# Rows 16 apart as one joint visit of 32-row matmuls, and both layer-0 stages in a row

**Profile.** How to read it: one execution, slowest core, us unless ns; L and a number is a source line. 1 busy time by engine, 2 the same in 40 slices (tenths; PEclk the granted TensorE clock), 3 DMA queues, 4 the chain that set the end, 5 groups by cost and what they waited for, 6 DMA issues and landing times.

```text
span 1042.0 us, 16507 instructions
## 1 busy us (share of the span) xinstructions
PE 1034.3 (99%) x4804; PEld 346.2 (33%) x4804; DVE 949.2 (91%) x536; ACT 764.4 (73%) x1293; POOL 877.5 (84%) x211
## 2 busy tenths in 40 slices
PE   8999999999999999999999999999999999999998
PEld 3333333333333333333333333333333333333332
DVE  5899998999989989899898989999899998998986
ACT  1777768778687877878777787776877878787782
POOL 3997978789787896978969788797878979789695
PEclk9999999999999999999999999999999999999999
DMA  9999096591967839478385974928869196792500
GB/s 239 250 256 268 22 236 148 134 237 38 229 141 160 193 94 233 97 180 209 86 185 119 217 171 106 225 70 195 183 142 234 37 230 135 165 212 67 119 1 8
DMA packets 67440, 163.36 MB, mean 157 GB/s; under 512 B 27936, under 2 KB 28192, under 8 KB 67360
## 3 DMA queue, kind: packets, MB, share of 16 engines
q1 hardware_dynamic: 66304, 160.49, 66.2%
q10 hardware_dynamic: 1056, 1.84, 0.7%
HBM read 160.69 MB, written 9.96 MB: 164 GB/s over the span
## 4 chain that ended last, share of the span: by engine, by line
PE 98%; DVE 1%; DMA 1%; ACTq 0%; issue 0%; ACT 0%; DVEq 0%
PE acc L634 97%; PE acc L658 1%; DMA w0t_sb<-w0t 1%; PE xk L650 0%; DVE zv L431 0%; DVE zv L410 0%; PE xk L667 0%; ACTq L211 0%; DVE sums L374 0%; ACTq L591 0%; ACT act_sb L488 0%; ACTq L590 0%; ACTq L589 0%; DVE rows L380 0%; DVEq L424 0%
## 5 line engine op out<-in xcount | busy, mean ns | idle before, releaser
L345 POOL TENSOR_TENSOR zp<-x0rot,half 128x2048 f32<-128x2048 f32 x192 | 871.8, 4571 | 150.4 <-ACT half L503 134.4
L410 DVE TENSOR_TENSOR zv<-x0rot,xk 128x2048 f32<-128x2048 f32 (+1 forms) x410 | 883.0, 2202 | 73.9 <-ACT xk L503 56.3
L634 PE MATMUL acc<-zv,w_sb 128*64 128x512 f32 x3160 | 712.1, 593 | 0.6 <-DVE zv L410 0.6
L634 PEld LDWEIGHTS acc<-zv,w_sb 128*64 128x64 f32 x3160 | 226.0, 137 | 454.1 <-issue 397.7
L634 PE MATMUL acc<-zp,w_sb 128*64 128x512 f32 x1536 | 362.4, 592 | 0.0
L503 ACT COPY xk<-act_sb 32x512 f32<-32x512 f32 x504 | 292.7, 581 | 67.3 <-DVE zv L410 61.3
L503 ACT COPY half<-act_sb 32x512 f32<-32x512 f32 x504 | 310.6, 616 | 7.8 <-ACT act_sb L488 0.9
L488 ACT ACTIVATE act_sb<-acc 128x512 f32<-128x512 f32 x96 | 57.3, 597 | 179.2 <-PE acc L634 171.5
L634 PEld LDWEIGHTS acc<-zp,w_sb 128*64 128x64 f32 x1536 | 111.4, 137 | 218.2 <-issue 216.5
L532 ACT COPY xk<-half 128x512 f32<-128x512 f32 x126 | 69.8, 587 | 1.5
L374 DVE TENSOR_REDUCE sums<-act_sb 128x32 f32<-128x512 f32 x96 | 65.0, 678 | 5.5 <-ACT act_sb L488 5.5
(11 more groups left out here) (15 smaller groups left out, 11.4 us busy)
## 6 DMA issues: line engine op xcount, KB each, us to landing
x0rot<-x_twice SPq DMA_DIRECT2D x380, 256.0 KB, 7.9
x0rot<-x_twice SPq DMA_DIRECT2D x254, 128.0 KB, 8.4
x0rep<-xt SPq DMA_DIRECT2D x126, 128.0 KB, 2.8
x_twice<-xt SPq DMA_DIRECT2D x64, 128.0 KB, 10.2
out<-rows SPq DMA_DIRECT2D x124, 12.0 KB, 6.5
x0rot<-x_twice ACTq DMA_DIRECT2D x4, 256.0 KB, 9.4
w_sb<-w SPq DMA_DIRECT2D x2, 512.0 KB, 15.9
x0rep<-xt ACTq DMA_DIRECT2D x2, 128.0 KB, 2.7
```

What stands on the lines that cost most here:

```text
L345: i = nc.gpsimd.tensor_tensor(zp[:, zi], x0rot[:, slot, CH * c:CH * c + CH, :], half1[:, o % 2, :].unsqueeze(1).to_broadcast([128, CH, PAI ...
L410: i = nc.vector.tensor_tensor(zv[:, z % NZV, 0:na], x0rot[:, slot, a:a + na, :], xk[:, :].unsqueeze(1).to_broadcast([128, na, PAIRW]), ALU ...
L634: last = nc.tensor.matmul(acc[half_of(w, k)][K * blk:K * blk + K, :], lhsT, z[:, i, BLK * blk:BLK * blk + BLK], start=first, stop=end)
```

**Starting point.**

- median of three runs: 1044.38 us (1043.62 to 1044.87)
- the profiled execution: 1043.84 us, span 1042.0 us, granted TensorE clock 0.999 of full speed
- TensorE matmul: busy 1034.3 us, 99% of the span, 4804 records
- VectorE: 949.2 us, 91%
- GpSimd: 877.5 us, 84%
- ScalarE: 764.4 us, 73%
- DMA: 163.36 MB, mean 157 GB/s
- chain that ended last: TensorE 98%, VectorE 1%, DMA 1%

**Task.**

```python
x0 = embeddings
xk = x0
outs = []
for W in (W0, W1, W2):
    xk = jax.nn.relu(jnp.einsum('bmd,bhd,mhk->bkd', x0, xk, W))
    outs.append(jnp.sum(xk, axis=2))
y = jnp.concatenate(outs, axis=1)
```

**Modification.** In the loop, a = 4 is no longer a rotation of each layer-0 stage. The products of rows r and r + 16 of both pairs of a period are formed by one GpSimd product of 64 x 512 (zj), out of four loads of rows (xj), and contracted by two matmul calls of 32 rows and 128 columns, whose weights (wj_sb) hold both blocks side by side. The layer-0 stages have two chunks of two rotations, and run one behind the other. relu writes four buffers of act_sb in place of two. The first period keeps its way of working layer 0.

```diff
-STAGES = [(0, 0), (2, -1), (0, 1), (1, 0), (1, 1), (2, 0)]
+STAGES = [(0, 0), (0, 1), (2, -1), (1, 0), (1, 1), (2, 0)]
...
-VEC_CHUNKS0 = [(0, 0), (0, 2), (0, 4)]
+VEC_CHUNKS0 = [(0, 0), (0, 2)]
+FIRST_CHUNKS0 = 3
...
+ACT_BUF = {0: 0, 1: 1, 2: 2, 3: 3, 4: 2, 5: 3}
...
+            def load_joint(t, u=None):
+                for j in range(2):
+                    for blk in range(2):
+                        pair = 2 * t + j if u is None else u * 6 + (2 * t + j)
+                        rows = xt[0:16, bass.ds(pair * PAIRW + BLK * blk, BLK)]
+                        src = bass.AP(tensor=rows.tensor, offset=rows.offset, ap=[[N, 16], [16 * N, 2], [1, BLK]])
+                        at = 32 * j + 16 * blk
+                        sp.dma_start(xj[at:at + 16, :, :], src).then_inc(xj_landed, 16)
...
             def next_pair(p, u=None):
-                k, t = (5, (p - 3) // 2) if (p - 3) % 2 == 0 else (1, (p - 2) // 2)
-                copied = When((p - 2) // 2, u).n(3, (p - 2) % 2 + 1)
+                k, t = (5, (p - 3) // 2) if (p - 3) % 2 == 0 else (2, (p - 2) // 2)
+                copier = When((p - 2) // 2, u)
+                per, c = set_ord(copier, p % 2)
+                copied = copier.n(per, c + 1)
                 read_vec, read_pool = vec_made(When(t, u), k, VEC_CH), pool_made(When(t, u), k)
 
-                sp.wait_ge(xk0_ready[0], copied)
+                if p % 2 == 0:
+                    sp.wait_ge(zj_ready, When(p // 2 - 1, u).n(1, 0))
+                    sp.sem_inc(gates_passed, 1)
+                    load_joint(p // 2, u)
+                sp.wait_ge(xk0_ready[half_of(copier, p % 2)], copied)
...
+            def joint(w):
+                pool.wait_ge(xj_landed, w.n(64, 0))
+                if w.u is not None or w.tc > 1:
+                    pool.wait_ge(joint_done, w.n(2, -2))
+                nc.gpsimd.tensor_tensor(zj[:], xj[:, 0, :], xj[:, 1, :], ALU.mult).then_inc(zj_ready, 1)
+
             def period(w):
-                for k in (1, 3, 4, 5):
-                    if not (w.tc == 0 and k == 1):
-                        stage(w, k)
+                if w.u is not None or w.tc > 0:
+                    joint(w)
+                    stage(w, 2)
+                for k in (3, 4, 5):
+                    stage(w, k)
...
             def period(w):
                 before = When(w.tc - 1, w.u)
-                fill_half1(w, 1)
                 fill_x0(w, 0)
-                fill_xk0(w, 1)
+                fill_half1(w, 2)
+                fill_x0(w, 1)
                 relu(before, 5)
-                fill_xk1(w, 1)
+                fill_xk0(w, 2)
+                fill_xk1(w, 2)
                 relu(w, 0)
-                fill_x0(w, 2)
                 fill_half1(w, 3)
+                relu(w, 1)
                 fill_xk0(w, 3)
                 fill_xk1(w, 3)
-                relu(w, 1)
+                relu(w, 2)
                 rest(w)
...
+            def joint(w):
+
+                pe.wait_ge(zj_ready, w.n(1, 0))
+                nc.tensor.matmul(acc[0][:, :], wj_sb[0:32, 0, :], zj[0:32, :], start=False, stop=True).then_inc(joint_done, 1)
+                acc_free(w, 1)
+                nc.tensor.matmul(acc[1][:, :], wj_sb[32:64, 0, :], zj[32:64, :], start=True, stop=False).then_inc(joint_done, 1)
+
...
             def period(w):
-                for k in range(6):
+                stage(w, 0)
+                joint(w)
+                for k in range(1, 6):
                     stage(w, k)
```

More of the change, by code:

```diff
@@ L38 @@
 VEC_CH = 5
-STAGES = [(0, 0), (2, -1), (0, 1), (1, 0), (1, 1), (2, 0)]
-VEC_START = [0, 3, 8, 11, 16, 21]
-VEC_ALL = 26
+STAGES = [(0, 0), (0, 1), (2, -1), (1, 0), (1, 1), (2, 0)]
+VEC_START = [0, 2, 4, 9, 14, 19]
+VEC_ALL = 24
 VEC_CHUNKS = [(0, 0), (0, 2), (0, 4), (1, 6), (0, 6)]
-VEC_CHUNKS0 = [(0, 0), (0, 2), (0, 4)]
+VEC_CHUNKS0 = [(0, 0), (0, 2)]
+FIRST_CHUNKS0 = 3
 PE_ORDER = [("v", 0), ("g", 0), ("v", 1), ("v", 2), ("g", 1), ("v", 3), ("v", 4), ("g", 2)]
-PE_ORDER0 = [("v", 0), ("v", 1), ("v", 2)]
+PE_ORDER0 = [("v", 0), ("v", 1)]
 TURNS = [4, 5]
@@ L72, in half_of @@
 def half_of(w, k):
-    return 0 if w.tc == NPERIOD else k % 2
+    return 0 if w.tc == 0 and k == 1 else k % 2
 def set_ord(w, k):
+    if w.tc == 0:
+        return 3, {0: 0, 1: 1, 4: 2, 3: 0, 5: 1}[k]
     if w.tc == NPERIOD:
@@ L85, in user_before, with act_made @@
         return 4, 1
-    return (k - 2, 0) if k >= 2 and not (w.tc == 0 and k == 3) else (k + 4, 1)
+    if w.tc == 0:
+        return {1: 0, 4: 1, 5: 3}[k], 0
+    return (k - 2, 0) if k >= 2 else (k + 4, 1)
+ACT_BUF = {0: 0, 1: 1, 2: 2, 3: 3, 4: 2, 5: 3}
+def act_made(w, k, more=1):
+    per, c = {0: (1, 0), 1: (1, 0), 2: (2, -1), 3: (2, 0), 4: (2, 0), 5: (2, 1)}[k]
+    return w.n(per, c + more)
 def big_ord(k):
-    return {1: -1, 3: 0, 4: 1, 5: 2}[k]
+    return {2: -1, 3: 0, 4: 1, 5: 2}[k]
 def vec_ord(tc, k):
     if tc == NPERIOD:
-        return -VEC_CH
-    return VEC_START[k] - (0 if tc == 0 and k == 0 else 5)
+        return -3
+    if tc == 0 and k < 2:
+        return FIRST_CHUNKS0 * k
+    return VEC_START[k] - 3
 def vec_made(w, k, chunks):
@@ L116, in loads_of, with half0_chunks, half1_chunks, build @@
             yield g, n * times if w.u is None else w.u * (n * 6 // NX) + n * times
[L119 to L132, removed]
+def half0_chunks(w, k):
+    if STAGES[k][0] == 0:
+        return FIRST_CHUNKS0 if w.tc == 0 else len(VEC_CHUNKS0)
+    return 1 + max(i for i, (s, _) in enumerate(VEC_CHUNKS) if s == 0)
+def half1_chunks():
+    return 1 + max(i for i, (s, _) in enumerate(VEC_CHUNKS) if s == 1)
+def build(nc, xt, w0, w0t, w0j, w1, w2, out):
     f32 = mybir.dt.float32
@@ L156, in build @@
         zp = sb("zp", [128, NZP, CH, PAIRW])
-        act_sb = sb("act_sb", [128, 2, BLK])
+        act_sb = sb("act_sb", [128, 4, BLK])
+        xj = sb("xj", [2 * M, 2, BLK])
+        zj = sb("zj", [2 * M, BLK])
+        wj_sb = sb("wj_sb", [2 * M, 2, 2 * K])
         half1 = sb("half1", [128, 2, PAIRW])
@@ L183, in build @@
         zp_ready, zp_used = sem("zp_ready"), sem("zp_used")
-        act_ready = [sem(f"act_ready{i}") for i in range(2)]
-        act_summed = [sem(f"act_summed{i}") for i in range(2)]
+        act_ready = [sem(f"act_ready{i}") for i in range(4)]
+        act_summed = [sem(f"act_summed{i}") for i in range(4)]
+        xj_landed, zj_ready, joint_done = sem("xj_landed"), sem("zj_ready"), sem("joint_done")
+        wj_zeroed, wj_landed, wj_summed = sem("wj_zeroed"), sem("wj_landed"), sem("wj_summed")
         rows_turned, rows_free = sem("rows_turned"), sem("rows_free")
@@ L253, in _ @@
             make_twice(3)
+            sp.wait_ge(wj_zeroed, 1)
+            for j in range(2):
+                for blk in range(2):
+                    at = 32 * j + 16 * blk
+                    sp.dma_start(wj_sb[at:at + 16, :, K * blk:K * blk + K], w0j).then_inc(wj_landed, 16)
+            load_joint(1)
             sp.wait_ge(xk0_ready[0], 1)
@@ L324, in _ @@
                                             channel_multiplier=1).then_inc(pick_made, 1)
+            nc.gpsimd.memset(wj_sb[:], 0.0).then_inc(wj_zeroed, 1)
             nc.gpsimd.memset(spread[:], 0.0).then_inc(spread_made, 1)
@@ L358, in _ @@
                     period(When(1 + j, u))
-            stage(When(NPERIOD), 1)
+            stage(When(NPERIOD), 2)
         @block.vector
@@ L370, in sum_over_d @@
                 layer, dp = STAGES[k]
-                per, c = set_ord(w, k)
-                h = half_of(w, k)
-                dve.wait_ge(act_ready[h], w.n(per, c + 1))
+                buf = ACT_BUF[k]
+                dve.wait_ge(act_ready[buf], act_made(w, k))
                 nc.vector.tensor_reduce(sums[:, (2 * w.tc + dp) % RING, layer, :],
-                                        act_sb[:, h, :].rearrange("p (b d) -> p b d", d=D),
-                                        axis=AX.X, op=ALU.add).then_inc(act_summed[h], 1)
+                                        act_sb[:, buf, :].rearrange("p (b d) -> p b d", d=D),
+                                        axis=AX.X, op=ALU.add).then_inc(act_summed[buf], 1)
             def turn(pair, pairs, layers):
@@ L382, in turn_period @@
             def turn_period(w):
-                dve.wait_ge(act_summed[1], w.n(3, set_ord(w, 1)[1] + 1))
+                dve.wait_ge(act_summed[2], act_made(w, 2))
                 dve.wait_ge(rows_free, w.n(1, 0))
@@ L395, in stage @@
                 for c, (s, a) in enumerate(chunks):
-                    na = CH if layer else min(CH, A0 - a)
+                    na = CH
                     if c == 0:
@@ L414, in stage @@
                     if c == 0:
-                        if k >= 2 and not (w.tc == 0 and k == 3):
+                        if w.tc == 0:
+                            if k > 3:
+                                sum_over_d(w, {4: 1, 5: 3}[k])
+                        elif k >= 2 and w.tc < NPERIOD:
                             sum_over_d(w, k - 2)
```

(107 more changed lines are left out.)

**Estimate beforehand.** TensorE, busy 1034.3 of 1042.0 us, was taken to set the end. 1044.4 us less 10 for saved matmuls plus 72 for waits on late rotations gave 1106 us, 8 times in 10 between 1084 and 1122.

**After the run.** New time over old: 1.0992, so slower.

| | before | after |
|---|---|---|
| median of four runs | 1044.62 us (1043.62 to 1050.27) | 1149.62 us (1148.55 to 1150.16) |
| ratio to before | 1 | 1.0992, 95% interval 1.0952 to 1.1032 |
| span of the profiled execution | 1042.0 us | 1147.4 us |
| granted TensorE clock, mean | 0.999 | 0.954 |
| TensorE busy | 1034.3 us, 99% | 1070.5 us, 93% |

The change made the kernel 10% slower. The time before is that of the runs made beside those of after. In the experiments the ratio is to runs of before made beside them, with medians of 1043.84 us (the first four experiments) and 1043.67 us (the last two).

What follows compares the result with a forecast made beforehand.

Steps and rivals of the forecast that it cites:

- the forecast of slower: Whole kernel: the change makes it slower, chance 0.92; faster 0.06, within 0.2% 0.02.
- The landing: Odd pair's loads at a period's end: x0rep and rotations 0 and 1 land at T+3.7, rotations 2 and 3 at T+8.2.
- the wait for the rotations: TensorE at stage (0,1): next stage's first chunk ready at T+12.7, undelayed T+7.9; 4.8 us a period, 72 us.
- The gain: TensorE, each looped period: eight records (1.8 us) replaced by a joint visit (1.06 us); about 0.7 us saved, 10 us in all.
- the case that the loads do not matter: Odd pair's rotations land before VectorE needs them, so only the saved matmuls count: 1034 us; faster was given 0.06.

Runs made afterwards that it cites:

- the first four experiments: Changed kernel with stage (0,1) on even-pair rotations, 1052.83 us; even-pair x0rep, 1149.09; both plus weights sum on GpSimd, 1034.58; zero-weight matmuls in TensorE gaps, 1148.91.
- the last two: Changed kernel with the weights sum on GpSimd alone, 1144.88 us; with that sum and stage (0,1) on even-pair rotations, 1046.95 us.

**Why the prediction was right in its cause and too low in its size.**

**Main cause.** The change put the layer-0 stage of the odd pair of a period right behind that of the even pair. The odd pair's rotations, the rotated rows of x0 that VectorE multiplies, go into a slot that the last stage of the period before still reads. So their loads are issued only from 2.9 us before TensorE ends that period, a moment called T. Before, a layer-2 stage lay between, and TensorE came to their first use 18.1 us behind T; now only 4.6 us of its work lie between. That it is this reading stage that holds the loads back is taken from the timeline, where the first of the pair's loads is issued 0.3 us behind the end of VectorE's last product there; no run gave the pair another slot. With VectorE's products of that stage reading rotations already there, all loads still made, the kernel took 1052.83 us in place of 1149.62: 97 of the 105 us. The prediction named this mechanism, and the forecast of slower held; its 1106 us, and the upper end of its range, 1122 us, were too low, because one term was too small and two were missing.

**The landing was put too early.** This is the step that failed: the wait for the rotations, forecast at 4.8 us a period, is 6.5. The prediction took the bytes of x0rep, the rows that ScalarE copies as the other operand of layer 0 and that are loaded first, and of each group of rotations at 229 GB/s, counted from the first issue of the rotations. It had rotations 0 and 1 land at T+3.7, rotations 2 and 3 at T+8.2. VectorE could start on them at T+5.3 and T+9.9 in the mean of 14 periods, 1.6 and 1.7 us later. With two products behind the second landing (4.6 us from its start to TensorE's next stage) that stage can begin at T+14.5, where undelayed it begins at T+8.0: the 6.5 us.

The rate was right, 219 to 237 GB/s in this stretch; the bytes were not. From 558.9 to 568.8 us, when rotations 0 and 1 had landed, the DMA engines moved 208 GB/s for 9.9 us, 2.06 MB, though x0rep and these rotations are only 1.57 MB. In that time nothing was issued but x0rep and the pair's rotations, and the engines had stood still before, so the other 0.5 MB, an estimated 2 us at 229 GB/s, were of rotations issued behind them. In the mean of the 14 periods it was 2.0 MB. One error took back part of another, by luck: the prediction counted from the issue of the rotations, although the bytes of x0rep, issued 1.8 us earlier, were in its sum; counted from the issue of x0rep it would have had the first landing at T+1.8, further off still.

**The clock was not in the sum, and was worth little.** Behind the idle gap of 2.9 us the granted clock was 0.50, and eight matmul records took 3.68 us in place of 1.89. The Trainium skill, TensorE: Matmul & The Clock Gate, "Terms", puts the penalty of throttled time at that time's share of withheld clock; an estimate by it, from the mean granted clock of 0.954, is 1147.4 x 0.046 = 53 us. The measurement decides otherwise: with matmuls on zero weights in the gaps the clock was 0.995 and the kernel took 1148.91 us, no less beyond the measurement's uncertainty. The periods tell the share that landing hides: 70.31 us against 63.02 with no late loads is 7.3, of which the landing explains 6.5, so half clock was worth about 0.8 us a period, what is left over; TensorE did begin the next stage at T+15.1 in the mean, 0.6 behind the T+14.5 that the landing allows. With the clock kept up it was 69.97 against 63.02, 6.95, and the landing, 0.5 us later in that run, explains all of it; why it was later is not known. Most of the slow matmuls ran while the next data were still awaited.

**The first looped period was overlooked.** VectorE's single sum of the joint weights took 12.60 us beside three GpSimd products, and TensorE idled 9.43 us. With the sum alone moved to GpSimd it took 0.48 us, and the kernel 1144.88 us: 4.7 us less, the rest of that gap being replaced by the wait for rotations. The prediction had looked only at the loop's steady state.

**What held.** The joint visit, the 32-row matmuls that replace one rotation of both layer-0 stages, runs as the trace of before had shown such records to run: pairs start together, and four records take 1.1 us, in place of eight records of 0.22 us. The gain was forecast at 0.7 us a period; with rotations, x0rep and sum all out of the way it is 0.58 us (63.60 to 63.02), and the kernel took 1034.58 us, the 1034 us that the prediction gave for the case that the loads do not matter.

**Sum.** From one period to the next 70.31 - 63.60 = 6.7 us, 14 times: 94 us. The other 11 of the 105 us are almost all in the first looped period: the first of these transposes stands at 139.15 us in place of 128.57, 10.6 later. By cause, with the clock's 0.8 being what the landing left over: 14 times 6.5 and 0.8, and the 10.6, less 14 times the 0.58 of the joint visit, are 105 us. ScalarE's 105 us of waits for x0rep, their sum over the whole run, added nothing: with that wait alone taken away the kernel took 1149.09 us. It would be the next limit, worth 12.4 us once rotations and sum are out of the way.

**What to carry to other kernels.**

Before stages are put in another order, look up for each buffer that is refilled who frees it last and how much work stands between that and its first new use; the slack that the old order gave is nowhere in the profile's waits, since nobody waited. When a landing is forecast from bytes over bandwidth, count from the first issue of the burst, and count also what the queue moves of the copies issued behind; here that was 0.4 to 0.5 MB, 2 us. A wait that is hidden behind a longer one shows large totals and is worth nothing until the longer one goes.

**What the runs showed of the hardware that was not expected.**

A VectorE sum with both inputs in SBUF stood still while GpSimd worked: 64 x 128 elements took 12.6 us in three of four traces and 3.76 us in the fourth, ending with the third and with the first of three GpSimd products of 4.6 us; made by GpSimd, the same sum took 0.48 us. The big products of VectorE, with one input in PSUM, took 2.28 us beside GpSimd all the time. The Trainium skill, SBUF — State Buffer, "Who interferes with whom", has such an instruction contend with a GpSimd instruction that reads SBUF, the later one being blocked until the first finishes. The trace with 3.76 us agrees; in those with 12.6 us the sum ended only with the third product, so that two further GpSimd products went ahead of it. Nothing here shows which of the two happens when.
